# A GroupNorm and convolution kernel: fourth band block and shared rows in every strip, early statistics rooms, paired stores

**Trace summary.** The page is one execution under the profiler, slowest core; times in us unless marked ns, Lnnn a source line. Parts: engine busy times, 40 slices in busy tenths (PEclk is TensorE's granted clock), DMA queues, the critical chain, the costliest instruction groups (busy, mean ns, idle before and its releaser), DMA issues.

```text
span 930.8 us, 18524 instructions; the slowest of 8 cores (927.4 to 930.8 us)
## 1 busy us (share of the span) xinstructions
PE 894.1 (96%) x6831; PEld 529.9 (57%) x6831; DVE 822.7 (88%) x760; ACT 700.2 (75%) x1027; POOL 718.4 (77%) x376
## 2 busy tenths in 40 slices
PE   1989999999999999999999999999999999999997
PEld 0346655655655655655566566656666666666641
DVE  0664999999998999999999999999998989898997
ACT  4746788788778788878778777887778777777761
POOL 0001588889888889889889988998889888888875
PEclk9999999999999999999999999999999999999998
DMA  9918678777878877767888998877788888888764
GB/s 196 218 27 186 131 165 187 173 173 157 177 166 186 179 164 174 170 149 179 189 201 193 202 201 196 190 171 183 173 198 189 199 191 203 192 194 200 179 153 105
DMA packets 130397, 164.29 MB, mean 177 GB/s; under 512 B 18740, under 2 KB 101252, under 8 KB 130308
## 3 DMA queue, kind: packets, MB, share of 16 engines
q1 hardware_dynamic: 130020, 162.99, 78.8%
q10 hardware_dynamic: 288, 0.13, 0.0%
HBM read 25.96 MB, written 16.78 MB: 46 GB/s over the span
## 4 chain that ended last, share of the span: by engine, by line
PE 84%; DVE 5%; SPq 4%; DMA 3%; ACT 2%; issue 2%; POOL 1%; DVEq 0%; ACTq 0%; POOLq 0%
PE fresh L857 26%; PE sums L872 21%; PE mixed_h L844 13%; PE side L904 6%; PE side L829 6%; PE side L811 3%; DVE sums L1080 3%; PE side L823 3%; PE side L803 3%; DMA band<-plane 2%; PE sums L803 1%; SPq L392 1%; PE sums L811 1%; SPq L362 1%; SPq L360 1%
## 5 line engine op out<-in xcount | busy, mean ns | idle before, releaser
L1080 DVE SCALAR_TENSOR_TENSOR sums<-plane,w_dw_sb,sums 128x1024 f32<-128x1024 f32 (+1 forms) x506 | 594.1, 1210 | 51.6 <-ACT sums L641 44.8
L463 POOL TENSOR_TENSOR filtered<-copied_h,gains 128x1024 f32<-128x1024 f32 x121 | 287.1, 2373 | 34.7 <-ACT copied_h L603 31.0
L857 PEld LDWEIGHTS fresh<-sq,filtered 128*128 128x128 f32 x2032 | 245.8, 191 | 96.6 <-ACT plane L614 49.9
L857 PE MATMUL fresh<-sq,filtered 128*128 128x128 f32 x2032 | 292.3, 287 | 1.0 <-ACT plane L614 1.0
L872 PE MATMUL sums<-band,diagonals 96*32 96x512 f32 (+2 forms) x2064 | 228.3, 582 | 2.6 <-DMA band<-plane 2.2
L614 ACT COPY plane<-fresh 128x512 f32<-128x512 f32 x254 | 149.5, 589 | 43.6 <-PE fresh L857 39.2
L479 POOL TENSOR_TENSOR gate<-second,gate 128x1024 f32<-128x1024 f32 x63 | 149.1, 2367 | 9.3 <-ACT gate L661 0.8
L483 POOL TENSOR_TENSOR X<-projected,X 128x512 f32<-128x512 f32 x62 | 79.7, 1286 | 97.0 <-ACT projected L673 97.0
L470 POOL TENSOR_TENSOR second<-product,second 128x1024 f32<-128x1024 f32 x63 | 150.5, 2390 | 2.9 <-DVE second L1080 2.9
L844 PE MATMUL mixed_h<-w_in_sb,spectra 64*128 64x256 f32 x1024 | 145.2, 402 | 2.0 <-ACT spectra L597 1.1
L603 ACT COPY copied_h<-mixed_h 128x1024 f32<-128x1024 f32 x121 | 121.5, 1004 | 31.8 <-PE mixed_h L844 31.7
(11 more groups left out here) (100 smaller groups left out, 711.2 us busy)
## 6 DMA issues: line engine op xcount, KB each, us to landing
band<-plane SPq DMA_DIRECT2D x756, 130.0 KB, 2.5
band<-plane SPq DMA_DIRECT2D x136, 129.8 KB, 2.4
X<-in_x SPq DMA_DIRECT2D x64, 256.0 KB, 5.4
result<-X SPq DMA_DIRECT2D x126, 128.0 KB, 2.5
stat_x<-in_x SPq DMA_DIRECT2D x32, 256.0 KB, 5.9
X<-plane SPq DMA_DIRECT2D x12, 130.0 KB, 2.5
filtered<-in_w SPq DMA_DIRECT2D x1, 288.0 KB, 6.3
sq<-in_square SPq DMA_DIRECT2D x2, 64.0 KB, 6.7
```

Of the source, the lines that this page charges most:

```text
L463: nc.gpsimd.tensor_tensor(filtered[:, u % UNITS, :, :], copied_h[:, u % 2, :, :], gains[:, :].unsqueeze(1).broadcast_to([128, 4, 2 * HID]) ...
L857: last = nc.tensor.matmul(bank[:, r, :], filtered[:, u % UNITS, 2 * (r % 2) + r // 2, HID * c:HID * c + HID], to_pixels, start=True, stop= ...
L1080: nc.vector.scalar_tensor_tensor(out=goes, in0=window(n, c, tap, row, rows), scalar=w_dw_sb[:, c, tap:tap + 1], in1=there, op0=ALU.mult, o ...
```

**Timings so far.**

- time, median of 3 runs: 933.26 us (932.45 to 934.74)
- profiled execution: 932.6 us; span of its slowest core 930.8 us (cores 927.4 to 930.8)
- TensorE (PE) busy: 894.1 us, 96% of the span
- VectorE (DVE) busy: 822.7 us, 88%
- ScalarE (ACT) busy: 700.2 us, 75%
- GpSimd (POOL) busy: 718.4 us, 77%
- TensorE share of the chain that ended last: 84%
- DMA: 164.29 MB, mean 177 GB/s; 27 GB/s in the third of 40 slices (46.5 to 69.8 us)

**Reference program.**

```python
x = x + conv3x3(sign(groupnorm(x)), sign(w0))        # x: (32, 64, 128, 128), float32
n = groupnorm(x)
h = einsum("oc,bchw->bohw", w_in, n)                 # 64 -> 256 channels
h = irfft2(rfft2(patches8x8(h)) * fft_params)        # per 8x8 patch
h = depthwise_conv3x3(h, w_dw)                       # 256 channels, zero padding
x1, x2 = split(h, 2, axis=1)                         # 128 and 128 channels
x = x + einsum("oc,bchw->bohw", w_out, gelu(x1) * x2)
```

**Modification.** The fourth block now exists in strips 0 to 59 and the shared rows in strips 0 to 41; the order of taps without a fourth block is gone. Of the statistics groups read a second time (16 to 31), the eight groups 18 to 25 are loaded at the start into the two rooms of `band`, which the copies of strips 0 and 1 may overwrite only when ScalarE has summed them; the statistics are done earlier (three ahead of the loop, eight in slots 0 to 3, then one in every fourth slot). Signs move to even slots. Stores of strips 0 to 55 are issued as groups of two strips, and in each slot of SyncE the lower rows are copied in front of the store, the loads and the upper rows.

```diff
--- before.py
+++ after.py
@@ -33,10 +33,15 @@
 UNITS = 3
 
 
-STAT_LEAD, SIGN_LEAD, CONV_LEAD, STEP_LEAD = 36, 21, 19, 1
+SIGN_LEAD, CONV_LEAD, STEP_LEAD = 22, 19, 1
 FIRST_FRAMES = 3
+
+PAIRED_STORES = N - 8
 FIRST_CONVS = CONV_LEAD + FIRST_FRAMES
-FIRST_STATS = STAT_LEAD // 2
+
+
+EARLY_STATS = (X_RING + 2, X_RING + 10)
+SLOTS_STATS = {0: (19, 20, 21), 1: (22, 23), 2: (24, 25), 3: (26,), 5: (27,), 9: (28,), 13: (29,), 17: (30,), 21: (31,)}
 FIRST_SIGNS = (SIGN_LEAD + 1) // 2
 WEIGHT_LOADS = 8
 
@@ -46,8 +51,6 @@
 
 TAIL = N - 4
 
-
-FOURTH = N - STAT_LEAD - 2
 FOURTH_TAP = 5
 
 SHARED_ROW = 6
@@ -56,13 +59,12 @@
 A_TAPS = tuple(3 * dy + dx for dx in range(PE_COLUMNS, 3) for dy in range(3))
 SEED_TAP = 0
 ADDED_TAP = 8
-ORDER = "BBBBBABABA"
-FOURTH_ORDER = "BBBBABBBA"
+ORDER = "BBBBABBBA"
 SHARED_ORDER = "BBBBaBaBaBAA"
 
 
 def fourth_copy(n):
-    return FOURTH <= n < TAIL
+    return n < TAIL
 
 
 def band_copies(n):
@@ -76,11 +78,10 @@
 
 def vector_ops(n):
 
-    fourth = fourth_copy(n)
-    taps = {"A": iter([tap for tap in A_TAPS if not fourth or tap != FOURTH_TAP]), "B": iter(range(SEED_TAP + 1, ADDED_TAP)),
+    taps = {"A": iter([tap for tap in A_TAPS if tap != FOURTH_TAP]), "B": iter(range(SEED_TAP + 1, ADDED_TAP)),
             "a": iter(SHARED_TAPS)}
     rows = {"A": (0, PS), "B": (0, PS), "a": (SHARED_ROW, PS - SHARED_ROW)}
-    order = SHARED_ORDER if shared(n) else FOURTH_ORDER if fourth else ORDER
+    order = SHARED_ORDER if shared(n) else ORDER
     return [(int(which == "B"), next(taps[which]), *rows[which]) for which in order]
 
 
@@ -113,6 +114,10 @@
     return max([i + 1 for i, op in enumerate(OPS) if op[:2] == (n, c) and row in (None, op[3])] or [0])
 
 
+def early_stats(g):
+    return EARLY_STATS[0] <= g < EARLY_STATS[1]
+
+
 def real(n):
     return 0 <= n < N
 
@@ -122,13 +127,8 @@
     out = {}
     if real(t + STEP_LEAD):
         out["step"] = t + STEP_LEAD
-    if t == 1:
-        out["stats"] = (FIRST_STATS,)
-    elif t == 0:
-        out["stats"] = (FIRST_STATS - 2, FIRST_STATS - 1)
-    elif t % 2 == 0 and t + STAT_LEAD < N:
-        out["stats"] = ((t + STAT_LEAD) // 2,)
-    if t % 2 == 1 and t + SIGN_LEAD < N:
+    out["stats"] = SLOTS_STATS.get(t, ())
+    if t % 2 == 0 and 0 <= t < N - SIGN_LEAD:
         out["sign"] = (t + SIGN_LEAD) // 2
     if (t + SIGN_LEAD) % STRIPS == 0 and t + SIGN_LEAD < N:
         out["mean"] = (t + SIGN_LEAD) // STRIPS
@@ -259,6 +259,7 @@
         conv_signs = sem("conv_signs")
         x_in = [sem(f"x_in{k}") for k in range(X_RING)]
         stat_in = [sem(f"stat_in{k}") for k in range(STAT_RING)]
+        early_in = [sem(f"early_in{k}") for k in range(EARLY_STATS[1] - EARLY_STATS[0])]
         band_in = [sem(f"band_in{k}") for k in range(BAND_RING)]
         stored = [sem(f"stored{k}") for k in range(X_RING)]
         last_stored = sem("last_stored")
@@ -312,6 +313,12 @@
         def group_x(g):
             return X[:, g % X_RING, :, :]
 
+        def stat_room(g):
+            if not early_stats(g):
+                return stat_x[:, g % STAT_RING]
+            slot, k = divmod(g - EARLY_STATS[0], 4)
+            return band[:, slot].rearrange("p g r w -> p (g r w)")[:, CHUNK * k:CHUNK * k + CHUNK].rearrange("p (r w) -> p r w", w=W)
+
         def strip_x(m):
             return X[:, (m // 2) % X_RING, PAIRS * (m % 2):PAIRS * (m % 2) + PAIRS, :]
 
@@ -346,10 +353,13 @@
         @block.sync
         def _(sp):
             def load_stat(g):
-                if g >= X_RING + STAT_RING:
+                if EARLY_STATS[1] <= g < EARLY_STATS[1] + STAT_RING:
+                    sp.wait_ge(summed, g - EARLY_STATS[1] + X_RING + 1)
+                elif g >= EARLY_STATS[1]:
                     sp.wait_ge(summed, g - STAT_RING + 1)
+                landed = early_in[g - EARLY_STATS[0]] if early_stats(g) else stat_in[g % STAT_RING]
                 for p in range(2):
-                    sp.dma_start(stat_x[64 * p:64 * p + 64, g % STAT_RING], rows_in(x, p, 2 * g, 2)).then_inc(stat_in[g % STAT_RING], 16)
+                    sp.dma_start(stat_room(g)[64 * p:64 * p + 64], rows_in(x, p, 2 * g, 2)).then_inc(landed, 16)
 
             def copy_rows(n, dy):
 
@@ -373,9 +383,12 @@
                 sp.wait_ge(top_padded, n // RING + 1)
                 if n == LAST:
                     for room in range(5):
-                        sp.wait_ge(stored[room], 128)
+                        sp.wait_ge(stored[room], 64)
                 elif n >= BAND_RING:
                     sp.wait_ge(started, n - BAND_RING + 1)
+                else:
+
+                    sp.wait_ge(summed, EARLY_STATS[0] + 4 * n + 4)
                 copy_rows(n, 0)
                 copy_rows(n, 1)
                 if fourth_copy(n):
@@ -387,7 +400,7 @@
 
             def load(g):
                 if g >= X_RING:
-                    sp.wait_ge(stored[g % X_RING], 64 * (g // X_RING))
+                    sp.wait_ge(stored[g % X_RING], 32 * (g // X_RING))
                 for p in range(2):
                     sp.dma_start(group_x(g)[64 * p:64 * p + 64], rows_in(x, p, 2 * g, 2)).then_inc(x_in[g % X_RING], 16)
 
@@ -401,38 +414,45 @@
                 sp.dma_start(dst, src).then_inc(weights_in, 16)
             for g in range(STRIPS // 2, X_RING):
                 load(g)
-            for g in range(X_RING, X_RING + STAT_RING):
+            for g in range(X_RING, EARLY_STATS[1] + STAT_RING):
                 load_stat(g)
+            def store_group(g):
+                sp.wait_ge(result_done, 2 * g + 2)
+                for p in range(2):
+                    sp.dma_start(rows_in(out, p, 2 * g, 2), group_x(g)[64 * p:64 * p + 64]).then_inc(stored[g % X_RING], 16)
+
             def store(n):
                 sp.wait_ge(result_done, n + 1)
                 for p in range(2):
                     sp.dma_start(rows_in(out, p, n, 1), strip_x(n)[64 * p:64 * p + 64]).then_inc(stored[(n // 2) % X_RING], 16)
 
             for t in range(N):
-                work = side_work(t)
                 if real(t - 2):
                     lower_rows(t - 2)
+                if 6 <= t < PAIRED_STORES + 5:
+                    if t % 2 == 0:
+                        store_group((t - 6) // 2)
+                elif PAIRED_STORES + 5 <= t < LAST:
+                    store(t - 5)
+                if t % 2 and X_RING <= (t + 25) // 2 < GROUPS:
+                    load((t + 25) // 2)
+                for g in side_work(t - 1)["stats"]:
+                    if EARLY_STATS[1] <= g < GROUPS - STAT_RING:
+                        load_stat(g + STAT_RING)
                 if real(t - 1):
                     upper_rows(t - 1)
-                if real(t - 4):
-                    store(t - 4)
-
-                if t % 2 == 0 and X_RING <= (t + 26) // 2 < GROUPS:
-                    load((t + 26) // 2)
-                for g in work.get("stats", ()):
-                    if g + STAT_RING < GROUPS:
-                        load_stat(g + STAT_RING)
             lower_rows(LAST - 1)
             upper_rows(LAST)
             lower_rows(LAST)
-            store(TAIL)
+            for n in range(LAST - 5, TAIL + 1):
+                store(n)
             store(TAIL + 1)
             store(TAIL + 2)
             sp.wait_ge(last_result, 1)
             last_store(sp, 0)
             for k in range(X_RING):
-                uses = (GROUPS - 1 - k) // X_RING + 1
-                sp.wait_ge(stored[k], 64 * uses - (32 if k == (GROUPS - 1) % X_RING else 0))
+                landed = sum(32 if 2 * g < PAIRED_STORES else 64 for g in range(k, GROUPS, X_RING))
+                sp.wait_ge(stored[k], landed - (32 if k == (GROUPS - 1) % X_RING else 0))
             sp.wait_ge(last_stored, 64)
 
         @block.gpsimd
@@ -532,8 +552,12 @@
                     act.wait_ge(x_in[g], 32)
                     rows = flat(group_x(g))
                 else:
-                    act.wait_ge(stat_in[g % STAT_RING], 32 * ((g - X_RING) // STAT_RING + 1))
-                    rows = flat(stat_x[:, g % STAT_RING])
+                    if early_stats(g):
+                        act.wait_ge(early_in[g - EARLY_STATS[0]], 32)
+                    else:
+                        uses = (g - EARLY_STATS[1]) // STAT_RING + 2 if g >= EARLY_STATS[1] else 1
+                        act.wait_ge(stat_in[g % STAT_RING], 32 * uses)
+                    rows = flat(stat_room(g))
                 if b >= 2 and k == 0:
                     act.wait_ge(side_full, mean_use(b - 2))
                 nc.scalar.activation(rows, rows, ACT.Copy, accum_out=x_sums[:, b % 2, k:k + 1]).then_inc(summed, 1)
@@ -688,12 +712,15 @@
             mean_part(1)
             sign_part(STRIPS // 2)
             sign_part(STRIPS // 2 + 1)
+            stat_part(X_RING)
             keep_turned(USES[-1, "T"])
+            stat_part(X_RING + 1)
             spread_part(0, USES[-1, "S0"])
             variance_part(USES[-1, "S1"])
             sign_part(STRIPS // 2 + 2)
             pad_top(0)
```

(12 more changed lines are left out.)

**Estimate beforehand.** The prediction took TensorE to set the pace in the first 26 strips. From 933.3 us it took off 14.8 for the loop and added 1.5 for start and DMA, giving 920 us, between 915 and 927.

**After the run.** Run time went down by 1.5%.

The kernel after takes 920.1 us (median of 4 runs, 919.4 to 920.45), the kernel before 933.93 us (932.45 to 934.74) beside it; the ratio is 0.9853, with a 95% interval from 0.9836 to 0.9870. The profiled execution took 920.45 us, its slowest core 918.6 us.

What follows compares the result with a forecast made beforehand.

Steps and rivals of the forecast that it cites:

- TensorE sets the pace in the early strips, and the shared rows shorten it: First 26 strips: TensorE busy 100 of 100 us; shared rows leave out an eighth of a 3.57 us run, 0.45 us.
- 26 x 0.57 = 14.8 us: First 26 strips: gates 13.26 instead of 13.83 us apart, as in the middle strips, saving 14.8 us.
- VectorE stays nearly full: Early strips: VectorE swaps one full tap for three small ones, staying nearly as full; 86.36 of 90 us in the middle stretch.
- The start, 1 us later: Strip 0 and slots 0 to 3: more copies, rooms summed first and three more ScalarE statistics cost 1 us.
- The DMA's load, 0.5 us for late copies: Early strips: DMA share rises from 0.78 to 0.90 plus statistics loads; occasional late copies cost 0.5 us.
- The rival: Early strips: share above 0.90, late band copies, TensorE waits 0.7 us for each of 26; 937 us; chance of slower 0.07.
- The tail as before: End of the kernel: the tail stays as before, with no gain or cost in the sum.

**Why the prediction was right, and which of its steps were wrong.**

**TensorE sets the pace in the early strips, and the shared rows shorten it: right.** The run of taps fell from 3.57 to 3.15 us and the usual distance of two gates from 13.73 to 13.31 us, the same 0.42 us. With the shared rows alone taken out of the first 26 strips again, and everything else kept, the distance was 13.72 us and the kernel took 928.2 us, although VectorE had less to do than in either kernel (248.65 us in a stretch of 290). The shorter run of taps is the main cause of the measured gain: 8.4 of the 11.75 us by which a median core became shorter lie in the early strips.

**The size of that term, 26 x 0.57 = 14.8 us for the early strips: wrong, it measured 8.4 us.** The 0.57 us was the difference between the mean distances of two gates in two stretches of the kernel before, 13.83 us without and 13.26 us with fourth block and shared rows, and it was taken although TensorE's own part gave only 0.45. The stretches differed in more than the form of a strip: in the early one four slots around an image boundary took 14.0, 14.4, 14.0 and 14.7 us on core 1 instead of 13.73, about 0.10 us per strip, and the later one ended with a slot of 12.9 us. The undisturbed slots differ by 0.42 us, which makes 26 x 0.42 = 10.9 us. Some 2.5 us of that are missing between gate 0 and gate 26. By the gates, medians over the cores, 0.7 us of it lie in the first slot (12.78 us before, 13.04 after), 0.7 in slots 6 to 12 around the image boundary, and 1.2 in slots 22 to 25, where the last run of taps, that of strip 26, had the shared rows already before (0.4 of the 1.2). A part is a wait of TensorE for VectorE's last tap of the strip before (the gate): on core 1, from 110 to 410 us, the matmuls of the taps waited 1.1 us for it in all, 0.3 us before. Their weight loads waited 3.6 us (0.4 before), but these overlap the matmuls, most were 0.17 us long, and slots with only such short ones took 13.31 us like undisturbed ones. For the rest no run shows the cause. The rows are of the list of waits of the kernel after (who waits and for whom, us in total, times, longest):

```profile
PEld sums L902 <- DVE gate L1110: 3.6, 13, 0.8
PE sums L902 <- DVE gate L1110: 1.1, 3, 0.7
```

VectorE was 278.06 us busy between 110 and 400 us, against 270.38 before: the prediction's remark that VectorE stays nearly full was right, but it drew no price from it.

**The start, 1 us later: wrong in sign, it came 2.2 us earlier.** The prediction counted four more copies, the rooms that must be summed and three more statistics against the start. Most of that fell into time that was idle: ScalarE stood 4.08 us waiting for TensorE's spectrum at 66 us before, and the DMA had its 27 GB/s slice; ScalarE's sum for the first strip began at 88.02 us on core 1, 0.3 us later than before. On the other side, the spectrum of strip 1 now goes ahead of a first convolution (with this order and that of the last stores put back, the first gate came 1.15 us later). The first strip's copies no longer hold up its taps on core 1, which started at 90.00 us before and at 88.13 us after; that is read from the traces, not from a run of its own. And the shorter run of taps acts here too, 3.22 us instead of 3.64 for the first strip: without the early shared rows the first gate came 0.5 us later, at 102.15 us.

**The DMA's load, 0.5 us for late copies: right in the share, too high in the wait.** The share rose from 0.78 to 0.91 on core 1, as forecast. Between 110 and 410 us TensorE waited 0 to 1.5 us in all for a band copy, depending on the core, and 0 to 0.9 us before; the medians differ by 0.2 us, and on core 1 the wait went from 0.9 to 0.5 us. The rival, that at a share above 0.90 the copies come late strip after strip, did not come true at the 0.90 to 0.92 of the eight cores. It was real without the new schedule: with fourth block and shared rows from strip 0 and nothing else changed the kernel took 954.3 us, 2% more than before, with 14.50 us per strip. What kept it away is the schedule of SyncE: with all of its three parts (the order of the issues, paired stores, early statistics) or any two of them the loop ran at 13.42 to 13.52 us, with the order alone at 13.72. The prediction named the risk but not what the schedule was for; it priced that part of the change as a cost.

**The tail as before: wrong, it became 1.0 us shorter.** Before, SyncE waited on core 1 until 901.3 us for the result of strip 59 in order to store it, with the copies for the last strip queued behind that store. After, the store stands behind the copies. With the old order of these stores and of the first spectrum the end took 44.8 to 46.7 us instead of 44.7 to 44.9, but in the median only 0.2 us more; the rest of the 1.0 us is not explained by a run. The Trainium skill says in "DMA: Bandwidth & Descriptors" (Anatomy of one DMA — SWDGE (gpsimd) path) that a DMA engine waits on no semaphore: the wait is the issuing sequencer's, ahead of the dispatch. The trace agrees for this DMA of SyncE: it issued nothing from 899.2 to 901.3 us, and the copies behind the store followed at once, while the DMA share had been 0.53 in between.

So 920 us was met by luck, as errors cancelled: the loop gave 6.4 us less than its term, the start 3.2 us more than its estimate, the end 1.0 us more, and the 0.5 us for the DMA did not appear apart from the loop. That makes 11.6 us for a median core, which measured 11.75. Of the 2 us that are left to the 13.8 us between the two times, 0.45 us are the more uneven cores of the kernel before (its slowest core gained 12.2 us); the rest is the difference between executions, as the profiled one took 932.6 us before, where the median is 933.93, and 920.45 us after, where it is 920.1.

**What to carry to other kernels.**

When two stretches of one trace are compared to price a change, compare undisturbed slots, and check the difference against what the bounding engine's instructions give: here 0.57 against 0.42 us per strip. A part of a change that looks like mere order or housekeeping can be what makes the other part possible: with 25.5 of 26.6 us of SyncE's time taken by issues, and copies that landed late at a DMA share above 1.0, the loop here lost 8% (14.50 against 13.42 us per strip). So count the issues of the new steady state in time, look at the time from issue to landing, and see what stands in front of the copies that are needed last. In an in-order issue queue, a store that waits for a result belongs behind the copies that are ready.

**What was not expected.**

That the waits for late copies cost twice: behind 2.12 us of idle in front of the taps the granted clock was 0.66 in the stretch of the run, which took 4.91 us instead of 3.22, in the kernel with fourth block and shared rows from strip 0 and the old schedule. Behind 3.80 us of idle it was 0.66 as well, and 4.83 us, at strip 1 of the kernel with the statistics back in the loop. And that VectorE's load could fall by 22 us in a 290 us stretch (270.38 to 248.65) with the undisturbed distance of two strips still 13.73 us, as long as TensorE's work per strip was not touched.
